# More matmuls of zeros around the routing stage of a gated attention and mixture-of-experts kernel

### Which function is being tuned?

```python
x = x + tanh(g_xattn) * attention(ctx, ctx, mask, padding, layernorm(x), Wq, bq, Wk, bk)
xf = layernorm(x).reshape(-1, 512)
logits = xf @ w_gate                              # 2048 x 8
top_logits, top_idx = top_k(logits, 2)
weights = softmax(top_logits)
# each (token, expert) pair is sorted by expert, goes through its expert, and comes back weighted
inter = silu(sorted_x @ wi_0[e]) * (sorted_x @ wi_1[e])
out = inter @ wo[e]
x = x + tanh(g_ffn) * (weighted sum of the two outs of each token)
```

### What does the change do?

Three matmuls of zeros are put behind the turn of tile 9 and two behind each turn of tiles 10 to 15, all into bank 2, with a wait there for the mask sums that bank 2 held; in front of the second count there are four in the place of three, and while the first rows are gathered there are twenty in the place of twelve. One is 128 weights columns by 512 moving columns in bf16. Nothing else is changed.

```diff
                 turn(i)
                 route(i - 1)
+                if i == NT - 7:
+                    pe.wait_ge(s_t2, NT - 1)
+                    warm(bank[2], 3)
+                if i >= NT - 6:
+                    warm(bank[2], 2)
                 if i == NT - 5:
                     count(0)
             route(NT - 1)
             pe.wait_ge(s_t2, NT)
-            warm(bank[3], 3)
+            warm(bank[3], 4)
             count(1)
             place(0)
...
             pe.wait_ge(s_wo, 16 * E)
             pe.wait_ge(s_slot, 1)
-            warm(ps_y[0], 12)
+            warm(ps_y[0], 20)
             pe.wait_ge(s_eid, 1)
             this = expert(0)
             rows_turn(0)
```

### Where does the old version spend its time?

One profiled execution on the slowest core, in us unless ns is written; L12 is line 12 of the kernel. 1 busy time (PEld: TensorE's weight loads), 2 busy tenths in 40 slices (PEclk: granted clock), 3 DMA queues, 4 the chain that ended last, 5 costly groups with the idle time before them and its releaser, 6 DMA issues.

```text
span 298.1 us, 5489 instructions
## 1 busy us (share of the span) xinstructions
PE 278.5 (93%) x1337; PEld 208.6 (70%) x1337; DVE 204.8 (69%) x528; ACT 180.7 (61%) x402; POOL 148.4 (50%) x179
## 2 busy tenths in 40 slices
PE   7789999989988799999999999999999999999960
PEld 3333466689743588888888888888888888888730
DVE  0779989998559856766767676767676675757510
ACT  2799998876954446464646555565646465555520
POOL 8234874290546416555455646465555546452342
PEclk9999999965555999999999999999999999999996
DMA  5999999959944315645747556636646554645400
GB/s 173 353 352 358 346 348 392 343 207 322 358 114 121 96 36 91 123 84 102 110 97 121 101 98 119 127 61 128 95 95 105 107 103 86 122 89 70 53 13 0
DMA packets 31821, 46.35 MB, mean 155 GB/s; under 512 B 5868, under 2 KB 16880, under 8 KB 31792
## 3 DMA queue, kind: packets, MB, share of 16 engines
q0 software_dynamic: 9008, 19.32, 35.3%
q1 hardware_dynamic: 19760, 26.54, 26.2%
q10 hardware_dynamic: 3024, 0.15, 0.5%
HBM read 28.62 MB, written 19.21 MB: 160 GB/s over the span
## 4 chain that ended last, share of the span: by engine, by line
PE 86%; DVE 6%; ACT 3%; issue 2%; POOLq 1%; POOL 0%; DVEq 0%; ACTq 0%
PE bank L982 36%; PE bank L1008 18%; PE bank L963 5%; PE bank L865 5%; PE bank L825 4%; PE bank L852 3%; PE bank L992 3%; DVE wi_lo L307 3%; PE bank L788 3%; PE bank L896 2%; PE bank L812 1%; PE bank L835 1%; PE bank L815 1%; PE bank L834 1%; PE bank L1018 1%
## 5 line engine op out<-in xcount | busy, mean ns | idle before, releaser
L514 POOL DMA_INDIRECT out_dram<-y_sb,slot_row x39 | 63.6, 1632 | 84.3 <-ACT y_sb L752 55.6
L1362 DVE TENSOR_TENSOR wo_lo<-wo_sb,wo_hi 128x512 fp32r<-128x512 f32 x76 | 49.2, 689 | 44.7 <-ACT wo_hi L737 44.7
L737 ACT ACTIVATE wo_hi<-wo_sb 128x512 fp32r x76 | 43.8, 623 | 43.9 <-PE bank L1008 38.3
L506 POOL DMA_INDIRECT xg<-normed_rows,slot_row x39 | 39.5, 1013 | 20.1 <-issue 10.4
L982 PE MATMUL bank<-wi_hi,xgT_hi 128*128 x156 | 45.7, 414 | 0.9 <-ACT xgT_hi L720 0.9
L982 PE MATMUL bank<-wi_lo,xgT_hi 128*128 x156 | 42.8, 396 | 0.0
L982 PE MATMUL bank<-wi_hi,xgT_lo 128*128 x156 | 42.5, 394 | 0.0
L727 ACT ACTIVATE gate<-bank 128x256 f32<-128x256 f32 x39 | 15.0, 386 | 39.8 <-PE bank L982 39.8
L982 PEld LDWEIGHTS bank<-wi_lo,xgT_hi 128*128 128x128 f32 x156 | 29.4, 189 | 6.9
L982 PEld LDWEIGHTS bank<-wi_hi,xgT_lo 128*128 128x128 f32 x156 | 29.2, 188 | 6.9
L982 PEld LDWEIGHTS bank<-wi_hi,xgT_hi 128*128 128x128 f32 x156 | 26.4, 189 | 4.8 <-issue 1.2
(11 more groups left out here) (165 smaller groups left out, 470.3 us busy)
## 6 DMA issues: line engine op xcount, KB each, us to landing
wi_sb<-in_L_ffn_wi_dram SPq DMA_DIRECT2D x16, 512.0 KB, 9.6
normed_rows<-wo_sb SPq DMA_DIRECT2D x4, 1024.0 KB, 8.0
out_dram<-wo_sb SPq DMA_DIRECT2D x4, 1024.0 KB, 10.0
wo_sb<-in_L_ffn_wo_dram SPq DMA_DIRECT2D x8, 512.0 KB, 8.4
wo_sb<-in_x_dram SPq DMA_DIRECT2D x3, 1024.0 KB, 10.0
before_hi<-in_ctx_dram SPq DMA_DIRECT2D x4, 256.0 KB, 9.2
wo_sb<-in_x_dram SPq DMA_DIRECT2D x2, 512.0 KB, 6.6
xg<-normed_rows,slot_row POOLq DMA_INDIRECT x39, 4.2
```

What stands on the lines that cost most here:

```text
L506: pool.indirect_dma_start(xg[:, q, :], None, rows, bass.IndirectOffsetOnAxis(ap=slot_row[:, j:j + 1], axis=0)).then_inc(s_g[q], 16)
L514: pool.indirect_dma_start(out, bass.IndirectOffsetOnAxis(ap=slot_row[:, j:j + 1], axis=0), y_sb[:, j % 2, :], None, bounds_check=tokens - ...
L737: act.activation(wo_hi[:, c, :], wo_sb[:, bass.ds(e, 1), c, :].rearrange("p a d -> p (a d)"), ACT.Copy).then_inc(s_woh, 1)
L1362: dve.tensor_tensor(wo_lo[:, c, :], wo_sb[:, bass.ds(e, 1), c, :].rearrange("p a d -> p (a d)"), wo_hi[:, c, :], ALU.subtract).then_inc(s_ ...
```

### What were the times without the change?

| | before |
|---|---|
| time, median of 3 runs | 299.95 us (299.58 to 301.61) |
| the profiled execution's own time | 300.15 us |
| its span | 298.1 us |
| TensorE busy (matmuls) | 278.5 us, 93% |
| VectorE busy | 204.8 us, 69% |
| ScalarE busy | 180.7 us, 61% |
| GpSimd busy | 148.4 us, 50% |
| TensorE in the chain that ended last | 86% of the span |

### What was expected?

TensorE at half clock was taken to bound nearly all of 61 to 84 us, and at full clock the span behind 103 us. 5.3 us gained, about 1.5 lost, 3.8 net: 296.2 us, range 294.0 to 301.0.

### What happened to the run time?

Change in run time: -0.98%.

| | before | after |
|---|---|---|
| time, median of 16 runs each | 300.76 us (299.44 to 303.07) | 297.69 us (296.55 to 300.15) |
| ratio of after to before, 95% interval | | 0.9902 (0.9878 to 0.9926) |
| span of the profiled execution | 298.1 us | 294.6 us |
| mean granted clock of TensorE | 0.935 | 0.973 |

The account below looks back on a forecast made before the run.

Parts of the forecast that it names:

- The saving in the turns: Turns of tiles 10 to 15: starts about 1.3 us apart instead of 2.45, plus 0.44 for zeros; some 0.7 us saved each.
- VectorE's 3.56 us of waiting for routes: VectorE's waits for the last routes, 2.73 and 0.83 us: the saving in six turns was enough to remove them.
- the second placing: TensorE's placing, 2.1 us at half clock: with the wait for the tile column it gives up to 1.7 us more.
- the wait for the tile column: A wait of 0.71 us: together with the second placing it gives up to 1.7 us more.
- a risk: In the placing: the clock may sink again while TensorE waits for VectorE; no separate size given.
- What it took off: At the gathers and placing: stored shares may hold the gathers and the clock may sink again; about 1.5 us lost.
- ScalarE's own work: Ahead of the gathers: it moves only about 3.2 us forward, so the stored shares may hold the gathers.
- The twenty zeros: At the first gather: 4.4 us at full clock, about what the first gather and its scaling took.
- The other side: At the turns: two zeros too few, clock falls, zeros cost 5.3 and some 2 us; about 306 us; slower by over 1% 0.18.

### Why was the prediction right, and where a step was off?

The main cause of the outcome is TensorE's clock at the turns of tiles 10 to 15. Before the change it fell to 0.50 at about 61 us; with the zeros it stayed at 1.00 until about 77 us, a turn and its route then started 1.68 us apart and not 2.45 us, and VectorE's wait for the last routes (2.73 us and 0.83 us) was gone. Three kernels show it: with the zeros behind the turns alone the time was 0.9916 of before (0.9872 to 0.9959); with all but those zeros it was 1.0066 (1.0025 to 1.0106); with the same number of zeros at the same places, but 8 columns wide and not 512, it was 1.0080 (1.0047 to 1.0112) and the clock fell as before. The Trainium skill, TensorE: Matmul & The Clock Gate, Part 1 (The HAM clock gate), says that the throttled state is the default and that activity releases it, with 1.2 and 2.4 GHz as its two levels. The traces agree as far as they go: 0.50 and 1.00 of the clock are what long stretches show.

- The saving in the turns was forecast as 0.7 us in each of six turns; it measured 2.45 - 1.68 = 0.77 us. VectorE's 3.56 us of waiting for routes fell away, as forecast.
- The step that failed: the prediction counted the second placing as work that a full clock makes shorter, put at 2.1 us at half clock what VectorE waits for of it (the whole took 4.34 us), and gave up to 1.7 us for it and for the wait for the tile column together. That wait was 2.04 us before and after. The two placings took 4.01 and 4.34 us before and 4.00 and 4.28 us after. The clock did fall again at about 77 us, which the prediction named as a risk, but that is not what kept the term from coming in: the pace of the placing did not follow the clock. In the kernel with twelve zeros at the gather and all else as in the change, the sixteen matmuls of the first placing ran wholly at 1.00 and took 4.02 us, against 4.01 us at 0.50 before. The rows of before (two), then of the kernel with twelve zeros, and its windows over the first placing (busy time by engine, then the clock):

```profile
80.05 4.01 PE L896 MATMUL bank<-region 128*128 128x128 f16 x16
...
84.11 4.34 PE L896 MATMUL bank<-early_small,region 128*128 128x128 f16 x16
...
77.65 4.02 PE L896 MATMUL bank<-region 128*128 128x128 f16 x16
...
77.65:79.65 2.00, 2.00 (x16) 1.31 (x12) 2.00 (x11) 1.99 (x4) 1.54 (x6) 1.00 1.05 404
79.65:81.70 2.05, 2.05 (x10) 1.05 (x8) 1.89 (x4) 2.05 (x5) 1.95 (x1) 1.00 1.05 406
```

  No trace has the second placing wholly at full clock, but its matmuls have the same form and duration (a median of 421 to 422 ns in both placings, before and after). What paces them is open; both operands are read in steps of 16 elements, and no run here changes that. Of the term only the wait for the tile column came in, from 0.71 to 0.26 us, as the first placing began 0.83 us and not 1.27 us behind the start of VectorE's step for the chosen experts. The gain at the slot rows was so 4.27 us and not 5.3 us.
- What it took off, about 1.5 us for the store of the shares, was right in kind and a little small: the slot rows gained 4.27 us and the first gather 2.40 us, so 1.9 us were lost there. With the shares stored about 5 us earlier (and two of three refinements of the inverse root left out) the first gather followed the start of the slot rows' last step by 0.5 us, and not by 2.6 us. The prediction put the delay down to ScalarE's own work, which moved 3.6 us forward (it forecast 3.2 us); what came last was GpSimd's inverse root, whose result ScalarE waited for, for 1.12 us. And behind the store stood a further holder that the prediction didn't see: TensorE's wait for the down projection's weights ahead of its zeros. With the store early and that wait in place the time was 0.9968 of before, with the wait moved away 0.9884.
- The twenty zeros were forecast at 4.4 us, all at full clock. They took 5.78 us, as they began at half clock, and still ended at 90.60 us, ahead of the rows' scaling at 91.6 us. The first turned rows did not wait for them. They seem to bring something, which the prediction did not count: with twelve in their place the clock was at half when the first experts ran (0.66 in 95 to 100 us), and the time was 0.9968 (0.9928 to 1.0009). But with the turns' zeros alone, which also leaves twelve there, it was 0.9916, so the size is open.
- The other side, that two zeros a turn are too few and the time is 306 us, did not come about: the clock held and the time was 297.69 us.

In sum, 3.8 us net were forecast and 2.86 us are seen in the traces, with a ratio of 0.9902: the mechanism at the turns was right; the term for the placing was not, since the placing takes as long at either clock.

### What carries over to other kernels?

Look at the granted clock slice by slice where TensorE is busy all the time but its matmuls are narrow: a stretch at 0.50 on the critical path was bought back here with wide zeros, which fitted between its waits. Place them for the whole stretch: here the kernel with the zeros at the gather alone is 2 us slower than before, and in its profile they ran mostly at half clock and the first turned rows waited for them, while behind held turns they ended before the rows came. Ask of each piece of work in the slow stretch whether its own rows get shorter at full clock: here turns (1.09 to 0.60 us) and routes (1.71 to 0.96 us) do, and the placing (4.01 and 4.02 us) does not. Then trace what the time gained runs into next: here 4.3 us at the slot rows met a store, and behind that a load, each of which had just been hidden before.

### What did the runs show of the hardware?

A full busy share did not go with a full clock here. In 65 to 70 us the kernel before, like the one with narrow zeros, shows TensorE busy for 5.00 of 5.00 us at a clock of 0.50; the kernel after shows 4.86 us busy at 1.00. The window of before:

```profile
65.00:70.00 5.00, 5.00 (x38) 5.00 (x38) 4.83 (x17) 2.50 (x6) 1.81 (x1) 0.50 1.03 297
```

Nor did every matmul get shorter with the clock. Four transposes took 1.09 us at 0.50 and 0.60 us at 1.00; sixteen placing matmuls took 4.01 us at 0.50 and 4.02 us at 1.00.

The way back to full clock varied. The change's zeros at the gather began at 84.82 us and the clock was 1.00 from about 87.5 us. Twelve zeros that began at 87.25 us ran for 5.19 us almost wholly at half, though their kernel's turns had been held too; before the change, twelve that began at 89.72 us ran for all of their 5.28 us at half. The Trainium skill, TensorE: Matmul & The Clock Gate, Part 1, says that the time to reach full clock varies from run to run of the same kernel; these traces, of three kernels, fit that, with less than 3 us after the change and 5 us or more in the other two.

GpSimd's inverse root, sixteen numbers a row, had one step of 1.95 us among steps of mostly some 0.22 us. In the kernel after it ran from 77.25 to 79.20 us, under VectorE's three one-hot operations from 77.24 to 79.11 us. GpSimd's timeline:

```profile
76.96 0.21 POOL L427 TENSOR_TENSOR tmp<-guess 128x16 f32<-128x16 f32 x1
77.25 1.95 POOL L428 TENSOR_TENSOR tmp<-tmp,veps 128x16 f32<-128x16 f32 x1
```

The Trainium skill, SBUF — State Buffer, Who interferes with whom, says that a VectorE instruction with two SBUF inputs contends with a GpSimd instruction that reads SBUF. This trace fits it. In the kernel before, another step of the same root took 1.92 us (81.66 to 83.58 us), again under these three operations of VectorE (81.64 to 83.51 us). After the change the step of 1.95 us lies on the chain to the store that the first gather waits for; no run here took it away by itself.
